# The third attention placed inside the loop of the first gated feed-forward, one batch behind it

### What is the reference?

```python
B, S, D, F, M = 8, 512, 256, 1024, 64
# first gated feed-forward (layer 1), on x normalised
xn = layernorm(x)
h = (xn - mean(xn)) * rsqrt(var(xn) + 1e-5) * ln_gamma + ln_beta
y = silu(h @ dequant(fc1_q) + fc1_bias)            # [B, S, F]
x = x + tanh(g_ffn[1]) * (xn + 0.5 * (y @ dequant(fc2_q) + fc2_bias))
# third attention (layer 2): one head of 256, keys from ctx
xn = layernorm(x)
q, k, v = xn @ Wq.T + bq, ctx @ Wk.T + bk, ctx @ Wv.T + bv
scores = where(mask == 0, -1e9, q @ k.T)           # [B, S, M]
x = x + tanh(g_xattn[2]) * (softmax(scores) @ v)
# next: the recurrent feed-forward of layer 2, batch after batch
```

### What does the change do?

The attention's turns are taken apart into pieces, and the feed-forward's four programs call them. In batch step 0 the keys, folded queries and values are made between the down-products. In steps 1 to 7 the attention of the batch before is spread: rows turned after up-product 4, scores after 6, weights turned after down-product 1, output after 2. The last batch's attention follows alone. The up-products use two PSUM banks in place of four. The feed-forward counts its adds in a semaphore of its own, and the attention counts two per tile in the one that the stages share. The weights of the recurrent feed-forward go to another place in memory and start to load after four batches of the attention. In the diff, the old attention's code is left out (it is printed above), and new functions are shown as they stand.

```diff
--- before.py
+++ after.py
@@ -380,6 +380,11 @@
                         sp.dma_start(dst, src).then_inc(later.weights_loaded, 16)
                     if later.early_sync_program:
                         later.early_sync_program(sp, env, later)
+                if s.name == "L1_ffn":
+
+                    for entered, at in ((s.sems["up_psum"], 1), (s.xnT_ready, 1), (s.var_ready, 2), (s.rstd_ready, 1)):
+                        sp.wait_ge(entered, at)
+                    clear_sems(sp, k + 1)
                 if s.sync_program:
                     s.sync_program(sp, env, s)
                 for later in plans[k + 1:k + 2]:
@@ -1445,7 +1450,7 @@
     s.a.at = s.previous.a.at
     s.hn, s.gb2, s.half_gate = take(TB, D), take(D), take(1)
     s.sems = {n: sem(f"{s.name}_{n}") for n in (
-        "setup", "var2_ready", "rstd2_ready", "hn_ready", "up_psum", "y_ready", "down_psum", "residual")}
+        "setup", "var2_ready", "rstd2_ready", "hn_ready", "up_psum", "y_ready", "down_psum", "residual", "added")}
     s.handed = s.previous
     s.pe, s.act, s.dve, s.pool = ffn1_pe, ffn1_act, ffn1_dve, ffn1_pool
 
@@ -1456,29 +1461,64 @@
 
 def ffn1_pe(pe, e, s):
     PS, nc = e.PS, e.nc
+    x = s.next
+
+    def up(i, n):
+        if n >= 2:
+            pe.wait_ge(s.sems["y_ready"], KF * i + n - 1)
+        for k in range(KD):
+            last = nc.tensor.matmul(PS[:, 2 + n % 2, :], s.w1[:, k, n * P:(n + 1) * P], s.hT[:, k, :],
+                                    start=k == 0, stop=k == KD - 1)
+        last.then_inc(s.sems["up_psum"], 1)
+
+    def down(i, t):
+        wait_for(pe, s.sems["added"], TB * i + t - 1)
+        pe.wait_ge(s.sems["y_ready"], KF * (i + 1))
+        for n in range(KF):
+            last = nc.tensor.matmul(PS[:, 6 + t % 2, 0:D], s.yT[:, n, t * P:(t + 1) * P], s.w2[:, n, :],
+                                    start=n == 0, stop=n == KF - 1)
+        last.then_inc(s.sems["down_psum"], 1)
+
     for i in range(B):
         pe.wait_ge(s.xnT_ready, KD * (i + 1))
-        for n in range(KF):
-            if n >= 4:
-                pe.wait_ge(s.sems["y_ready"], KF * i + n - 3)
-            for k in range(KD):
-                last = nc.tensor.matmul(PS[:, 2 + n % 4, :], s.w1[:, k, n * P:(n + 1) * P], s.hT[:, k, :],
-                                        start=k == 0, stop=k == KD - 1)
-            last.then_inc(s.sems["up_psum"], 1)
-        for t in range(TB):
-            if t == TB - 1 and i + 1 < B:
-                ffn1_front_pe(pe, e, s, i + 1)
-
-            pe.wait_ge(e.x_updated, s.x_before + TB * i + max(t - 1, 0))
-            pe.wait_ge(s.sems["y_ready"], KF * (i + 1))
-            for n in range(KF):
-                last = nc.tensor.matmul(PS[:, 6 + t % 2, 0:D], s.yT[:, n, t * P:(t + 1) * P], s.w2[:, n, :],
-                                        start=n == 0, stop=n == KF - 1)
-            last.then_inc(s.sems["down_psum"], 1)
+        for n in range(4):
+            up(i, n)
+        if i > 0:
+            xattn2_turn_rows(pe, e, x, i - 1)
+        for n in range(4, 6):
+            up(i, n)
+        if i > 0:
+            xattn2_scores(pe, e, x, i - 1)
+        for n in range(6, KF):
+            up(i, n)
+        if i == 0:
+            xattn2_keys(pe, e, x)
+        down(i, 0)
+        if i == 0:
+            xattn2_queries_of_keys(pe, e, x, 0)
+            xattn2_queries_of_keys(pe, e, x, 1)
+        else:
+            xattn2_turn_probs(pe, e, x, i - 1)
+        down(i, 1)
+        if i == 0:
+            xattn2_queries_of_keys(pe, e, x, 2)
+            xattn2_values_of_keys(pe, e, x, 0)
+        else:
+            xattn2_out(pe, e, x, i - 1)
+        down(i, 2)
+        if i == 0:
+            xattn2_values_of_keys(pe, e, x, 1)
+            pe.wait_ge(x.sems["v_ready"], B // 2)
+        else:
+            pe.wait_ge(e.x_updated, s.x_before + 2 * TB * i)
+        if i + 1 < B:
+            ffn1_front_pe(pe, e, s, i + 1)
+        down(i, 3)
 
 
 def ffn1_act(act, order, e, s):
     PS, nc = e.PS, e.nc
+    x = s.next
     act.wait_ge(s.weights_loaded, 16 * len(s.loads))
 
     def front(i):
@@ -1488,13 +1528,25 @@
             nc.scalar.activation(s.hT[:, k, :], PS[:, k, :], ACT.Identity, bias=s.beta[:, k:k + 1],
                                  scale=s.gamma[:, k:k + 1]).then_inc(s.xnT_ready, 1)
 
+    def silu(i, n):
+        act.wait_ge(s.sems["up_psum"], KF * i + n + 1)
+        if n == 0:
+            wait_for(act, s.sems["down_psum"], TB * i)
+        nc.scalar.activation(s.yT[:, n, :], PS[:, 2 + n % 2, :], ACT.Silu, bias=s.b1[:, n:n + 1]).then_inc(s.sems["y_ready"], 1)
+
     front(0)
     for i in range(B):
-        for n in range(KF):
-            act.wait_ge(s.sems["up_psum"], KF * i + n + 1)
-            if n == 0:
-                wait_for(act, s.sems["down_psum"], TB * i)
-            nc.scalar.activation(s.yT[:, n, :], PS[:, 2 + n % 4, :], ACT.Silu, bias=s.b1[:, n:n + 1]).then_inc(s.sems["y_ready"], 1)
+        for n in range(4):
+            silu(i, n)
+        if i > 0:
+            xattn2_copy_rows(act, e, x, i - 1)
+        for n in range(4, KF):
+            silu(i, n)
+        if i == 0:
+            xattn2_copy_keys(act, e, x)
+        else:
+            xattn2_exponentials(act, e, x, i - 1)
+            xattn2_copy_probs(act, e, x, i - 1)
         if i + 1 < B:
             front(i + 1)
 
@@ -1547,22 +1599,46 @@
 
 def ffn1_dve(dve, order, e, s):
     PS = e.PS
+    x = s.next
+
+    def add_down(i, t):
+        dve.wait_ge(s.sems["down_psum"], TB * i + t + 1)
+        if t == 0:
+            dve.wait_ge(s.sems["residual"], 2 * (i + 1))
+        tile = e.x_all[:, (B - 1 - i) * TB + t, :]
+        dve.scalar_tensor_tensor(tile, PS[:, 6 + t % 2, 0:D], s.half_gate, tile, ALU.mult, ALU.add)\
+            .then_inc(s.sems["added"], 1)
+
     for i in range(B):
+        if i > 0:
+            xattn2_norm(dve, order, e, x, i - 1)
         if i + 1 < B:
             ffn1_first_norm(dve, order, e, s, i + 1)
+        if i > 0:
+            xattn2_rows(dve, e, x, i - 1)
+        if i + 1 < B:
             ffn1_second_norm(dve, order, e, s, i + 1)
             ffn1_rows(dve, order, e, s, i + 1)
-        for t in range(TB):
-            dve.wait_ge(s.sems["down_psum"], TB * i + t + 1)
-            if t == 0:
-                dve.wait_ge(s.sems["residual"], 2 * (i + 1))
-            tile = e.x_all[:, (B - 1 - i) * TB + t, :]
-            dve.scalar_tensor_tensor(tile, PS[:, 6 + t % 2, 0:D], s.half_gate, tile, ALU.mult, ALU.add)\
-                .then_inc(e.x_updated, 1)
+        if i > 0:
+            xattn2_shift(dve, order, e, x, i - 1)
+            xattn2_sums(dve, order, e, x, i - 1)
+        else:
+            xattn2_masks(dve, order, e, x)
+        add_down(i, 0)
+        add_down(i, 1)
+        if i > 0:
+            xattn2_add(dve, e, x, i - 1)
+        else:
+            xattn2_add_bias(dve, e, x, 0)
+        add_down(i, 2)
+        if i == 0:
+            xattn2_add_bias(dve, e, x, 1)
+        add_down(i, 3)
 
 
 def ffn1_pool(pool, order, e, s):
     nc = e.nc
+    x = s.next
     pool.wait_ge(s.sems["setup"], 1)
 
     def front(i):
@@ -1581,6 +1657,8 @@
         order.mark(nc.gpsimd.tensor_tensor(s.xng, s.xng, bias, ALU.add))
         order.settle()
         nc.gpsimd.tensor_tensor(tiles, tiles, s.xng, ALU.add).then_inc(s.sems["residual"], 1)
+        if i > 0:
+            xattn2_power(pool, e, x, i - 1)
         if i + 1 < B:
             front(i + 1)
 
@@ -1595,181 +1673,244 @@
         s.loads.append((w, n[c].rearrange("p (k n) -> p k n", k=KD)))
     s.loads += [(s.bq, n["bq"]), (s.bk, n["bk"]), (s.bv, n["bv"].broadcast_to([P, D])),
                 (s.mask.bitcast(I32), T["mask_L2"].rearrange("(t p) s -> p t s", p=P))]
+    s.a.at = s.a.at + KF * S
     take = s.a.take
     s.keep, s.bias = take(TB, SC), take(TB, SC)
+    s.rows = take(TB, D)
+    s.mean_var, s.var_eps, s.rstd = take(TB, 2), take(TB), take(TB)
     s.kT = take(KD, B * SC)
     s.bq_wide = take(KD, P)
     s.qk = take(KD, B * SC)
     s.qk_bias = take(B * SC)
     s.v = take(B, D)
-    s.sc, s.probs = take(2, TB, SC), take(2, TB, SC)
+    s.sc, s.probs = take(TB, SC), take(TB, SC)
     s.maxes, s.sums, s.scale = take(TB), take(TB), take(TB)
     s.probsT = take(TB, P)
+    s.handed = s.previous
     s.sems = {n: sem(f"{s.name}_{n}") for n in (
-        "k_psum", "k_ready", "qk_psum", "qk_ready", "v_psum", "v_ready", "setup", "scores", "shifted_ready",
-        "exp_ready", "pT_psum", "pT_ready", "out_psum", "scaled")}
-    s.pe, s.act, s.dve, s.pool = xattn2_pe, xattn2_act, xattn2_dve, xattn2_pool
...
+X2_BANK_S, X2_BANK_PT = 4, 5
+
+def xattn2_keys(pe, e, s):
+    pe.wait_ge(e.sems_cleared, s.k - 1)
+    pe.sem_inc(e.spare, 1)
+    pe.wait_ge(s.weights_loaded, 16 * len(s.loads))
+    for f in range(KD):
+        for k in range(KD):
+            last = e.nc.tensor.matmul(e.PS[:, 4 + f, :], s.wk[:, k, f * P:(f + 1) * P], e.ctx2T[:, k, :, 0:SC],
```

(262 more changed lines are left out.)

3 lines of the change are left out of this document (removed).

### What does the profiler show before the change?

The page is one execution under the profiler, slowest core; times in us unless marked ns, Lnnn a source line. Parts: engine busy times, 40 slices in busy tenths (PEclk is TensorE's granted clock), DMA queues, the critical chain, the costliest instruction groups (busy, mean ns, idle before and its releaser), DMA issues.

```text
span 2621.5 us, 38656 instructions
## 1 busy us (share of the span) xinstructions
PE 2421.4 (92%) x13932; PEld 1596.9 (61%) x13932; DVE 1329.4 (51%) x2952; ACT 948.6 (36%) x2226; POOL 591.4 (23%) x548
## 2 busy tenths in 40 slices
PE   7997999999999988989998989988984999999998
PEld 4444776676666664446665745444653777777776
DVE  7886654754455458873321733348883322222222
ACT  2366555444555542322221212234642222222221
POOL 3233221360100103112230100024454111111111
PEclk8998999999999999999999579999995999999999
DMA  5013001030100102000001069002126112222221
GB/s 192 1 33 109 17 9 49 33 121 1 49 25 25 49 13 79 1 1 17 1 1 34 0 221 332 22 0 105 50 74 249 32 33 33 33 33 33 33 33 25
DMA packets 73755, 144.53 MB, mean 55 GB/s; under 512 B 11592, under 2 KB 62536, under 8 KB 71120
## 3 DMA queue, kind: packets, MB, share of 16 engines
q1 hardware_dynamic: 41280, 100.94, 11.3%
q0 software_dynamic: 16368, 26.23, 5.0%
q10 hardware_dynamic: 15936, 15.03, 2.0%
HBM read 107.42 MB, written 71.09 MB: 68 GB/s over the span
## 4 chain that ended last, share of the span: by engine, by line
PE 77%; DVE 11%; issue 5%; ACT 4%; DMA 1%; POOL 1%; SPq 0%; ACTq 0%; DVEq 0%; POOLq 0%
PE PS L2079 13%; PE PS L2101 7%; PE PS L2498 4%; PE PS L1475 4%; PE PS L1465 4%; PE PS L2510 4%; PE PS L1806 3%; PE PS L1817 3%; PE PS L2567 3%; PE PS L2558 3%; PE PS L2532 3%; PE PS L586 2%; PE PS L661 2%; DVE mem L1105 2%; PE PS L2603 2%
## 5 line engine op out<-in xcount | busy, mean ns | idle before, releaser
L2079 PE MATMUL PS<-mem,ctx2T 128*128 x1136 | 349.8, 461 | 2.0 <-ACT ctx2T L2142 1.2
L2079 PEld LDWEIGHTS PS<-mem,ctx2T 128*128 128x128 f32 x1136 | 211.6, 191 | 108.3 <-issue 4.1
L2261 POOL DMA_INDIRECT out_x<-xnT,moe_small x71 | 110.3, 1554 | 485.4 <-ACT xnT L2156 481.4
L2225 DVE TENSOR_TENSOR ctx2T<-PS,ctx2T 128x352 f32<-128x352 f32 x142 | 74.5, 525 | 243.3 <-PE PS L2079 243.3
L2101 PE MATMUL PS<-mem,moe_small 128*128 x852 | 195.8, 380 | 1.1 <-DVE moe_small L2233 1.1
L2101 PEld LDWEIGHTS PS<-mem,moe_small 128*128 128x128 f32 x852 | 156.7, 191 | 19.7 <-issue 1.4
L1105 DVE RECIPROCAL mem<-PS 128x512 f32<-128x512 f32 x48 | 160.8, 3350 | 10.6 <-PE PS L655 10.5
L2230 DVE COPY moe_small<-PS 128x512 f32<-128x512 f32 x71 | 49.1, 692 | 173.9 <-PE PS L2089 173.9
L1100 DVE TENSOR_REDUCE mem<-PS 128x32 f32<-128x2048 f32 x48 | 109.9, 2289 | 51.0 <-PE PS L611 50.7
L320 POOL TENSOR_TENSOR rstd<-var_eps,minus_half 128x4 f32<-128x4 f32 x25 | 25.3, 1011 | 478.9 <-DVE var_eps L276 345.0
L2883 DVE TENSOR_REDUCE moe_small<-PS 128x2 f32<-128x1024 f32 x64 | 78.5, 1226 | 102.7 <-PE PS L2558 102.7
(11 more groups left out here) (368 smaller groups left out, 4631.6 us busy)
## 6 DMA issues: line engine op xcount, KB each, us to landing
slots<-in_trash_rows SPq DMA_DIRECT2D x8, 4290.0 KB, 63.8
mem<-in_L_ffn_experts SPq DMA_DIRECT2D x8, 2176.0 KB, 14.0
xn<-unit_rows SPq DMA_DIRECT2D x15, 512.0 KB, 4.0
xn<-slots ACTq DMA_DIRECT2D x53, 130.0 KB, 2.1
x_all<-in_x SPq DMA_DIRECT2D x8, 512.0 KB, 8.3
mem<-unit_rows SPq DMA_DIRECT2D x8, 512.0 KB, 4.1
out_x<-x_all ACTq DMA_DIRECT2D x8, 512.0 KB
unit_rows<-moe_small SPq DMA_DIRECT2D x7, 512.0 KB, 2.9
```

The source lines that it names most:

```text
L2079: last = nc.tensor.matmul(PS[:, 1 + 2 * g + half, 0:HE], m.rowT[:, j % 2, k, :], w[:, :, at:at + HE], start=k == 0, stop=k == KD - 1)
L2261: nc.gpsimd.indirect_dma_start(s.T["out"], bass.IndirectOffsetOnAxis(s.token[:, j % 4:j % 4 + 1], 0), m.result[:, j % 4, :], None, compute ...
```

### How long did it take before?

| | |
|---|---|
| median time | 2621.72 us |
| profiled execution's own time | 2623.59 us |
| its span | 2621.5 us |
| mean granted TensorE clock | 0.956 |
| TensorE busy | 2421.4 us (92%) |
| VectorE busy | 1329.4 us (51%) |
| ScalarE busy | 948.6 us (36%) |
| GpSimd busy | 591.4 us (23%) |

### What was predicted before the run?

TensorE bounds the first gated feed-forward's loop; no engine at full speed bounds the third attention, at half clock. 16 + 36 + 18 + 7.6 + 1.5 = 79 us instead of 116.5, 37 us less: 2585 us, range 2574 to 2597.

### Faster or slower?

Change in run time: -1.4%.

The changed kernel takes 2585.91 us (median of four, 2584.48 to 2587.23) beside 2622.71 us for the kernel before on the same chip: 36.8 us less, a ratio of 0.9864 with a 95% interval of 0.9849 to 0.9878. The profiled execution's span is 2582.4 us at a mean granted clock of 0.968.

A forecast was written before the change was run, and what follows sets the result against it.

The forecast's parts named there:

- keys, folded queries, values in step 0: Attention setup, ending 17.6 us after the feed-forward before the change, was forecast to cost the loop's first batch about 16 us.
- seven attentions in the loop: Seven batches' attention in the feed-forward loop was forecast to add 36 us, making the loop's period about 35 us.
- new small waits: An allowance of 1.5 us for small waits newly caused by the change.
- the last batch alone: Last attention batch, still a chain: 18 us estimated instead of 22.9 us, with statistics ahead and without batch six's pieces between.
- normalisation of the next stage: The stage behind the attention was forecast to keep its 7.6 us of normalisation, from 1527.0 to 1534.57.
- TensorE's work in a turn: A third-attention turn keeps TensorE busy nearly all its 10.77 us at half clock; estimated 5.2 us at full clock.
- each link of the chain has a dense product to hide behind: Rows, scores, shift, exponentials, transposed weights and output each have a dense product of several microseconds to hide behind.
- VectorE was to get about 7.6 us more per batch: In the feed-forward loop VectorE, busy 8.52 us a batch, was forecast about 7.6 us more and still room.
- The danger named, that the links miss their gaps: Slower if chain links miss their gaps, above all with two up-projection banks: 12 us per batch instead of 5.2, 2632 us.

### Why was the prediction right?

The prediction was 2585 us in a range of 2574 to 2597 us; the kernel takes 2585.91 us instead of 2622.71 us. It said that the loop of the feed-forward, in which TensorE has no room, would grow by the attention's TensorE work at full clock alone, and that the rest of each turn would pass beside the loop's products. Both held.

The main cause: in the loop an attention costs only TensorE's own work, and in a stage of its own it cost a whole turn. A turn of the separate attention was limited differently at each clock. At half clock, as in most of the stage, TensorE was busy for 24.39 of 25.00 us, VectorE's adds waited 0.5 and 0.8 us for its output, and a turn took 10.77 us. At full clock TensorE has only 5 us of products in a turn, and VectorE's program (statistics, a wait for the power on GpSimd that each normalisation needs, rows, shift, sums, adds) takes 9.65 us. In the feed-forward's loop TensorE was busy for 28.66 of 29.53 us and VectorE for 8.52. Put there piece by piece, an attention adds 5.22 us to a step, nearly all of it TensorE's own 4.96 us; VectorE's program runs beside the dense products.

Seven turns of the separate attention, from the first batch's power to the last one's, took 65.5 us (1438.44 to 1503.96): the first two were shorter, 4.6 and 8.0 us, the third 9.8 us, the last four 10.8 us each. Seven attentions in the loop take 36.5 us. That is 29.0 us of the 37.3 us that were saved between the start of the feed-forward and the next stage's first product (79.2 us are left of 116.5 us). Another 5.4 us come from the making of keys, folded queries and values with the first batch's statistics (20.4 us up to the first power, now 15.0 us in step 0), and 2.9 us from the last batch (23.0 us from its power to its last add, now 20.1 us with its statistics). The first power, in the kernel before:

```profile
1438.44 1.02 POOL rstd L320
```

How much of that is overlap and how much is clock was measured on the kernel before, with idle products (whose results nobody reads) that held TensorE at full clock in the separate attention, seven to a turn. Its first and last power, and the first products of the next stage (1813):

```profile
1440.20 1.02 POOL rstd L320
...
1501.14 1.02 POOL rstd L320
...
1524.29 10.56 PE PS L1813 x24
```

The seven turns took 60.9 us, 4.6 us less. One of them lasted 11.03 us, with TensorE busy throughout, since the idle products of two turns fell into it; at 9.65 us for that one too it would be 6.0 us less. So with the clock counted first, 5 to 6 of the 29.0 us come from the clock and 23 to 24 us from the overlap. That kernel as a whole gained 14.75 us, since the idle products also held the clock behind the turns: from the last batch's power to the next stage's first product 23.2 us passed instead of 30.6, and that stage's first 24 matrix instructions took 10.56 us instead of 13.22. The change leaves this behind: its last batch runs at a clock of 0.50 from 1475.70 on, and the same 24 instructions take 13.33 us. No run shows whether idle products there would make the changed kernel faster still.

Where the pieces stand matters as much. With the four pieces together behind one dense product the loop's step was 44.53 us instead of 34.75, and the kernel took 2654.62 us, 31.6 us slower than with the attention apart: TensorE waited some 5 us more in every step, and the clock fell to half for the products behind the wait, which cost about 4.5 us more.

The sum, term by term:

| term | predicted | measured |
|---|---|---|
| keys, folded queries, values in step 0 | 16 us | 15.0 us (44.55 - 29.53) |
| seven attentions in the loop | 36 us | 36.5 us (7 x 5.22), the small waits included |
| new small waits | 1.5 us | 0 beside these: 7 x 0.26 us are in the 5.22 us |
| the last batch alone | 18 us | 20.1 us (1468.54 to 1488.66) |
| normalisation of the next stage | 7.6 us | 7.6 us (1488.66 to 1496.24) |
| together | 79 us | 79.2 us, instead of 116.5 us |

That the sum is met so closely is in part luck: two terms were too large, by 1.0 and 1.5 us, two too small, by 0.5 and 2.1 us, and the errors cancel.

- TensorE's work in a turn, estimated as 5.2 us at full clock, half of what a turn at half clock showed, held: the attention's four groups of products took 0.87, 1.73, 0.44 and 1.92 us at full clock. It could be read off because TensorE was busy for nearly all of a half-clock turn.
- That each link of the chain has a dense product to hide behind held in every step. It was closer than the "several microseconds" of the prediction: in the loop's second step the exponentials ended at 1245.62 and TensorE came to turn them at 1246.92, a margin of 1.3 us.
- VectorE was to get about 7.6 us more per batch; it got 11.8 us (20.28 - 8.52). The 4 us more than forecast are not new work: three of the shift's operations stretched from 0.42 us to 0.66, 2.46 and 2.00 us while GpSimd made the feed-forward's residual. The room in the loop swallowed it.
- The last batch, 18 us in the prediction, took 20.1 us: 2.6 us up to its power (the feed-forward's last add and the statistics, 1468.54 to 1471.15) and 17.5 us from there to its last add. The half clock is not what the estimate missed, since it started from rows at half clock (22.9 us by its reading, 23.0 us by the rows). It gives no working for what it took off, so which piece was too short stays open.
- The danger named, that the links miss their gaps, was the right one, and its price was too low: 12 us a batch, 2632 us, was forecast for that case, and with all four pieces in one gap a batch cost 44.53 - 29.53 = 15.0 us. The prediction does not mention that the clock may fall behind such a wait, as it did there.
- Giving up two of the four PSUM banks for the up-products cost nothing: in step 0, where the eight stand in a row, they take 13.73 us with two banks, and in the kernel before they took 13.75 us with four.

What stays open: the 79.2 us here against 116.5 us are 37.3 us, and the medians differ by 36.8 us; what the rest of the kernel adds or takes away is below what these runs resolve. Overlap and clock were parted in the separate attention only; in the loop a wait cost both at once.

### What carries over to other kernels?

A stage bound by a chain through several engines costs, inside a loop that one engine fills, only that engine's share of it, if the other engines have room there and every link of the chain has a product to pass behind it; so price the move by that engine's work at the clock of the loop, and check link by link that the one before is done in time. Pieces that stand back to back in such a loop can be worse than a stage of their own, as here by 31.6 us. Before crediting overlap or clock with a gain, hold the clock up with unread products that fit into the waits, and look at what the stage is then bound by.

### What did the hardware show that I had not expected?

In this kernel VectorE's operations on two inputs from SBUF stand still while GpSimd works on SBUF: 2.46 and 2.00 us instead of 0.42. The timeline of the changed kernel in step 1 (1655, 1657 and 1659 are GpSimd's residual; 1849 to 1857 the attention's shift; 1791 its exponentials, 1758 the turning of its weights):

```profile
1238.01 1.89 POOL L1655 TENSOR_TENSOR mem<-xn,tg 128x1024 f32<-128x1024 f32 x1 [1.50 <-DVE mem L1596]
...
1239.07 0.42 DVE L1849 TENSOR_TENSOR mem<-PS,mem 128x256 f32<-128x256 f32 x1 [1.14 <-PE PS L1749]
...
1239.53 0.66 DVE L1851 TENSOR_TENSOR mem<-mem 128x256 f32<-128x256 f32 x1
...
1239.98 2.41 POOL L1657 TENSOR_TENSOR mem<-mem 128x1024 f32<-128x1024 f32 x1
...
1240.22 2.46 DVE L1853 TENSOR_TENSOR mem<-mem 128x256 f32<-128x256 f32 x1
...
1242.47 2.41 POOL L1659 TENSOR_TENSOR x_all<-x_all,mem 128x1024 f32<-128x1024 f32 x1
...
1242.71 0.42 DVE L1855 TENSOR_REDUCE mem<-mem 128x4 f32<-128x256 f32 x1
1243.16 2.00 DVE L1857 TENSOR_TENSOR mem<-mem 128x256 f32<-128x256 f32 x1
...
1245.20 0.42 ACT L1791 ACTIVATE mem<-mem 128x256 f32<-128x256 f32 x1 [0.66 <-DVE mem L1857]
...
1246.92 0.60 PE L1758 MATMUL PS<-consts,mem 128*64 128x128 f32 x4
```

Line 1853 (two operands of 128x256 added) takes 2.46 us and ends 0.3 us after GpSimd's 2.41 us operation does; line 1857 takes 2.00 us beside the next one and ends 0.3 us after it. Line 1849, which reads one input from PSUM (PS), and the reduction of line 1855, which has one input, take their usual 0.42 us beside GpSimd. The control is the kernel with the pieces together, whose shift runs when GpSimd is done: there the two stretched operations take 0.42 us in all eight batches. The Trainium skill, "SBUF — State Buffer", section "Who interferes with whom", says that a VectorE instruction with two SBUF inputs contends with a GpSimd instruction that reads SBUF and that the later one is blocked until the first is through; it is what these rows show, the reduction that is spared included.

Also new to me: at half clock TensorE can be busy for 24.39 of 25.00 us with the attention's small products and the clock stays at 0.50 through that stretch, while the same turns with seven unread products each (3.0 us of a turn of 9.65 us) ran at 1.00 over the whole of that stretch.
